# Two buffers for the self-attention stack, a new order of loads, setup and steady work, and filler matrix products during the fill

**Trace summary.** The page is one execution under the profiler, slowest core; times in us unless marked ns, Lnnn a source line. Parts: engine busy times, 40 slices in busy tenths (PEclk is TensorE's granted clock), DMA queues, the critical chain, the costliest instruction groups (busy, mean ns, idle before and its releaser), DMA issues.

```text
span 548.0 us, 11188 instructions; the slowest of 8 cores (531.0 to 548.0 us)
## 1 busy us (share of the span) xinstructions
PE 467.4 (85%) x4408; PEld 379.7 (69%) x4408; DVE 357.4 (65%) x734; ACT 259.1 (47%) x478; POOL 154.5 (28%) x248
## 2 busy tenths in 40 slices
PE   3666978878799989899989989989898999869784
PEld 2455756666588777787778767877786778758573
DVE  3785476777775859667977787777756675734320
ACT  0223221223248644855395529542945466354543
POOL 0443051223223243315421533143312312311201
PEclk9795688789959999999999999998968899998898
DMA  7951213332405050404141414131312220220000
GB/s 220 322 152 31 68 48 99 79 79 69 117 22 126 17 145 17 127 21 126 41 121 28 129 37 99 32 96 50 78 41 60 69 69 12 59 67 2 16 5 21
DMA packets 45557, 41.31 MB, mean 75 GB/s; under 512 B 9888, under 2 KB 44064, under 8 KB 45120
## 3 DMA queue, kind: packets, MB, share of 16 engines
q1 hardware_dynamic: 30144, 28.00, 18.9%
q10 hardware_dynamic: 15360, 12.60, 9.4%
HBM read 12.51 MB, written 2.10 MB: 27 GB/s over the span
## 4 chain that ended last, share of the span: by engine, by line
PE 34%; DVE 16%; ACT 13%; ACTq 11%; issue 10%; SPq 8%; DMA 6%; POOL 3%; POOLq 0%; DVEq 0%
ACTq L1159 11%; PE sc L417 6%; SPq L279 5%; PE A L390 3%; PE A L391 3%; PE A L392 3%; ACT pt_c L1144 3%; DVE z_s L822 2%; PE C L390 2%; DMA stack_t_s<-parts_s 2%; DVE z_c L822 2%; ACT L1151 2%; DMA tqk<-in_ext 2%; ACT hid_x L1151 2%; PE C L391 2%
## 5 line engine op out<-in xcount | busy, mean ns | idle before, releaser
L417 PE MATMUL sc<-stack_t_s 64*128 64x128 f32 (+1 forms) x512 | 46.0, 302 | 6.4 <-DMA stack_t_s<-parts_s 6.1
L417 PEld LDWEIGHTS sc<-stack_t_s 64*128 64x128 f32 (+1 forms) x512 | 37.0, 204 | 18.6 <-issue 9.5
L417 PEld LDWEIGHTS sc<-stack_t_c 64*128 64x128 f32 (+1 forms) x512 | 34.9, 195 | 20.4 <-issue 16.1
L417 PE MATMUL sc<-stack_t_c 64*128 64x128 f32 (+1 forms) x512 | 43.5, 293 | 5.2 <-DMA stack_t_c<-parts_c 4.8
L822 DVE TENSOR_REDUCE z_s<-sc 128x8 fp32r<-128x1024 f32 x32 | 39.0, 1220 | 13.1 <-PE sc L406 13.0
L822 DVE TENSOR_REDUCE z_c<-sc 128x8 fp32r<-128x1024 f32 x32 | 38.9, 1214 | 10.1 <-PE sc L417 10.0
L1144 ACT ACTIVATE pt_s<-sc 128x1024 f32<-128x1024 f32 x32 | 32.3, 1023 | 22.8 <-PE sc L406 22.7
L1144 ACT ACTIVATE pt_c<-sc 128x1024 f32<-128x1024 f32 x32 | 32.4, 1027 | 11.4 <-PE sc L417 6.8
L1332 POOL TENSOR_TENSOR qkf_s<-tqk,consts 128x512 f32<-128x512 f32 x16 | 20.8, 1299 | 53.1 <-DVE tqk L808 36.2
L1332 POOL TENSOR_TENSOR qkf_c<-tqc,consts 128x256 f32<-128x256 f32 x16 | 13.6, 850 | 66.2 <-DVE tqc L808 66.1
L1338 POOL TENSOR_TENSOR rstd<-rstd,mhalf 128x1 f32<-128x1 f32 x48 | 29.5, 615 | 3.8
(11 more groups left out here) (283 smaller groups left out, 1413.2 us busy)
## 6 DMA issues: line engine op xcount, KB each, us to landing
stack_t_s<-parts_s ACTq DMA_DIRECT2D x96, 64.0 KB, 2.2
stack_t_s<-parts_s SPq DMA_DIRECT2D x96, 64.0 KB, 2.2
stack_t_c<-parts_c SPq DMA_DIRECT2D x96, 64.0 KB, 2.2
stack_t_c<-parts_c ACTq DMA_DIRECT2D x96, 64.0 KB, 2.3
rows_in<-in_x SPq DMA_DIRECT2D x16, 128.0 KB, 2.6
xt_f<-in_x_t SPq DMA_DIRECT2D x16, 128.0 KB, 2.3
rows_in<-in_ctx_t SPq DMA_DIRECT2D x16, 128.0 KB, 2.3
out<-o_out SPq DMA_DIRECT2D x16, 128.0 KB, 2.0
```

The source lines that it names most:

```text
L417: mm = pe.matmul(sc[:, r, g * P:(g + 1) * P], a, b, start=(g == 0), stop=(last and g == G - 1), skip_group_check=True)
```

**Starting point.**

| quantity | before |
|---|---|
| median of 3 runs | 545.49 us (544.68 to 547.34) |
| profiled execution, its own time | 549.83 us |
| profiled core's span (core 4, the slowest) | 548.0 us |
| spans of the eight cores in it | 531.0 to 548.0 us |
| TensorE products busy | 467.4 us, 85% of the span, 4408 products |
| TensorE weight loads busy | 379.7 us, 69% |
| VectorE busy | 357.4 us, 65% |
| ScalarE busy | 259.1 us, 47% |
| GpSimd busy | 154.5 us, 28% |
| mean granted clock of TensorE, by core | 0.903 (core 4) to 0.941 (core 3) |

**Task.**

```python
def layer(x, y):
    h = ln1(x)
    q, k, v = rope((h @ wq + bq) / 4), rope(h @ wk + bk), h @ wv + bv
    x = x + softmax(causal(q @ k.T)) @ v @ wo + bo          # per head
    h = ln2(x)
    q, k, v = rope((h @ cq + bcq) / 4), rope(y @ ck + bck), y @ cv + bcv
    x = x + softmax(q @ k.T) @ v @ co + bco                 # no mask
    h = ln3(x)
    return x + gelu(h @ w1 + b1) @ w2 + b2
x = layer(x, ctx)
attn = softmax(x @ ctx.T)                                   # one head, 256 features
out = tanh(concat([x, attn @ ctx]) @ W + b) + x
```

**Modification.**

- The self-attention stack gets two buffers, and the cross-attention stack keeps one. The fixed rows are written into all three.
- Of the 12 copies of a tile, the four that need only the high parts (`sdas`, `sdac`, both halves at once) become steps of their own on SyncE, which wait for the high parts. The other eight are four on SyncE (half 0) and four on ScalarE (half 1). Semaphores no longer alternate by tile.
- The order of the loads, of the setup, of the bank choices and of all steps on all five engines is new. The bias of q and k is a load of its own, and the load of the cross-attention weights comes later.
- TensorE gets 124 filler products of 512 columns (`warm`) and 10 of 128 columns (`warm0`), which write the bank C0 before it has real use. They stand between its steps from the setup to the first feed-forward product.
- Some explicit waits move from one step to another (expc1, y_c, pvc0, ct_hi, xres_s).

The diff, cut to its core; the orders of VectorE, ScalarE and GpSimd change in the same way and are left out but for a few lines.

```diff
 R = 4
 RC = 8
 RT = 2
-NB = {'cw': 4, 'vaug_s': 3, 'vaug_c': 4, 'xres_s': 2, 'xres_c': 4, 'x3t': 1}
+NB = {'stack_s': 2, 'stack_c': 1, 'cw': 4, 'vaug_s': 3, 'vaug_c': 4, 'xres_s': 2, 'xres_c': 4, 'x3t': 1}
 EPS = 1e-5
 NEG = -3.0e38
 AFTER = -float(2 ** 100)
...
 SETUP = {
-    "pe": ("cm_sqk", "nb_sqk", "nb_cq", "cm_cq", "nb_sv", "cm_sv", "fold1", "fold2", "bf1m"),
-    "dve": ("init", "reps", "masks", "cen_sqk", "ext", "b_sqk", "lo_sqk", "b_cq", "cen_cq", "b_sv", "cen_sv", "lo_cq", "vbt", "lo_sv", "lo_f2", "b_out", "b_f1", "lo_f1"),
-    "act": ("hi_sqk", "hi_cq", "hi_sv", "hi_f2", "sc_f1", "hi_f1"),
-    "pool": ("hi_ckv", "lo_ckv", "hi_t2", "lo_t2"),
+    "pe": ("cm_sqk", "nb_sv", "cm_sv", "nb_sqk", "fold1", "fold2", "nb_cq", "cm_cq", "bf1m"),
+    "dve": ("init", "reps", "masks", "cen_sqk", "ext", "lo_f2", "cen_sv", "b_sv", "lo_sqk", "b_sqk", "vbt", "lo_sv", "b_out", "b_cq", "cen_cq", "lo_cq", "b_f1", "lo_f1"),
+    "act": ("hi_f2", "hi_sqk", "hi_sv", "hi_cq", "sc_f1", "hi_f1"),
+    "pool": ("hi_t2", "lo_t2", "hi_ckv", "lo_ckv"),
 }
...
-        stack_t = {c: sb(f"stack_t_{c}", [P, 2, 2, G, P], F32R) for c in "sc"}
+        stack_t = {c: ring(f"stack_t_{c}", [P, 2, 2, G, P], NB["stack_" + c], F32R) for c in "sc"}
+
+        def stack(c, t):
+            return stack_t[c][t % NB["stack_" + c]]
+
...
+            def l_bq_(t):
+                sp.dma_start(bias_rows[:, 0:2, :].rearrange("p a n -> p (a n)"), d["rows"][0:2 * E].partition_broadcast(P)).then_inc(ld["bq"], 16)
+
             def l_bias_(t):
-                sp.dma_start(bias_rows[:, :, :].rearrange("p a n -> p (a n)"), d["rows"].partition_broadcast(P)).then_inc(ld["bias"], 16)
+                sp.dma_start(bias_rows[:, 2:, :].rearrange("p a n -> p (a n)"), d["rows"][2 * E:].partition_broadcast(P)).then_inc(ld["bias"], 16)
 
...
-                    for qk in range(2):
-                        sp.dma_start(stack_t[c][3:P:4, qk, :, :, :].rearrange("p h g q -> p (h g) q").bitcast(F32),
-                                     extra[:, 2 * i + qk, :].unsqueeze(1).broadcast_to([2 * HD, PAIRS, P]).bitcast(F32)).then_inc(ld["rows"], 16)
+                    for tile in stack_t[c]:
+                        for qk in range(2):
+                            sp.dma_start(tile[3:P:4, qk, :, :, :].rearrange("p h g q -> p (h g) q").bitcast(F32),
+                                         extra[:, 2 * i + qk, :].unsqueeze(1).broadcast_to([2 * HD, PAIRS, P]).bitcast(F32)).then_inc(ld["rows"], 16)
...
-            def stacks(c, half, t, landed):
-
+            def high_rows(c, t, landed):
+                for x in range(4):
+                    sp.dma_start(stack(c, t)[0:P:4, :, x // 2, 2 * (x % 2):2 * (x % 2) + 2, :].rearrange("p a g q -> p a (g q)").bitcast(F32),
+                                 parts[c][32 * x:32 * x + 32, 0:4:2, :].bitcast(F32)).then_inc(landed, 16)
+
+            def sdas_(t):
+                sp.wait_ge(s["h_s"], t + 1)
+                high_rows("s", t, sd_sa)
+
+            def sdac_(t):
+                sp.wait_ge(s["h_c"], t + 1)
+                high_rows("c", t, sd_ca)
+
+            def mixed_rows(c, half, t, landed):
                 for x in (2 * half, 2 * half + 1):
-                    for part, of in enumerate((slice(0, 4, 2), slice(1, 3), slice(0, 4, 3))):
-                        sp.dma_start(stack_t[c][part:P:4, :, half, 2 * (x % 2):2 * (x % 2) + 2, :].rearrange("p a g q -> p a (g q)").bitcast(F32),
-                                     parts[c][32 * x:32 * x + 32, of, :].bitcast(F32)).then_inc(landed[t % 2], 16)
+                    for part, of in ((1, slice(1, 3)), (2, slice(0, 4, 3))):
+                        sp.dma_start(stack(c, t)[part:P:4, :, half, 2 * (x % 2):2 * (x % 2) + 2, :].rearrange("p a g q -> p a (g q)").bitcast(F32),
+                                     parts[c][32 * x:32 * x + 32, of, :].bitcast(F32)).then_inc(landed, 16)
 
             def sds0_(t):
                 sp.wait_ge(s["l_s"], t + 1)
-                if t >= 1:
-                    sp.wait_ge(s["p2s0"], t)
-                stacks("s", 0, t, sd_s0)
+                mixed_rows("s", 0, t, sd_s0)
 
             def sdc0_(t):
                 sp.wait_ge(s["l_c"], t + 1)
-                if t >= 1:
-                    sp.wait_ge(s["p2c0"], t)
-                stacks("c", 0, t, sd_c0)
+                mixed_rows("c", 0, t, sd_c0)
 
...
-            l_wqk_(0); l_par_(0); l_bias_(0); ldx_(1); l_wc_(0); l_cst_(0); ldx_(3); l_vb_(0); ldx_(0); ldxt_(0)
-            ldx_(2); l_wo_(0); sp.wait_ge(ld["wqk"], 16); l_wv_(0); l_ext_(0); ldc_(6); l_wf2_(0); l_wt2_(0)
-            l_wt1_(0); ldxt_(2); ldc_(7); ldxt_(1); sp.wait_ge(*setup("ext")); l_rows_(0)
-            sp.wait_ge(*setup("nb_sv")); ldc_(0); ldc_(1); sp.wait_ge(*setup("cm_sv")); ldc_(2); ldc_(4); ldc_(3)
...
+            ldxt_(1); l_wqk_(0); l_par_(0); ldxt_(0); l_cst_(0); l_wt1_(0); l_wv_(0); l_wf2_(0); ldxt_(2); l_wt2_(0)
+            l_ext_(0); ldx_(0); l_vb_(0); ldx_(2); l_bias_(0); l_wo_(0); l_bq_(0); sp.wait_ge(*setup("ext"))
+            l_rows_(0); l_wc_(0); ldc_(6); sp.wait_ge(*setup("lo_sv")); l_wf1_(0); sp.wait_ge(*setup("nb_cq"))
+            ldc_(0); ldx_(4); sp.wait_ge(*setup("cm_cq")); ldc_(2); ldc_(4); ldc_(1); ldc_(3); ldx_(1); ldc_(5)
+            ldxt_(3); ldc_(7); ldx_(3); sp.wait_ge(s["st1"], 2); ldx_(5); sdas_(0); ldxt_(4); sds0_(0); sdas_(1)
+            sds0_(1); ldxt_(5); zds_(0); sp.wait_ge(s["p2s0"], 1); sds0_(2); sp.wait_ge(s["p2s1"], 1); sdas_(2)
+            zds_(1); ldxt_(6); ldx_(6); sp.wait_ge(s["p2s0"], 2); sdas_(3); sds0_(3); zds_(2); ldxt_(7); sdac_(0)
+            sdc0_(0); sp.wait_ge(s["p2s0"], 3); sds0_(4); sp.wait_ge(s["p2s1"], 3); sdas_(4); zds_(3); ldx_(7)
+            zdc_(0); ldxt_(8); sp.wait_ge(s["p2s0"], 4); sds0_(5); zds_(4); sp.wait_ge(s["p2c0"], 1); sdc0_(1)
...
+            def warm0(count):
+                for _ in range(count):
+                    pe.matmul(C0[:, 0:P], vaug["c"][3][:, 0:P], vaug["c"][3][:, 0:P], start=True, stop=True,
+                              skip_group_check=True)
+
+            def warm(count):
+
+                for _ in range(count):
+                    pe.matmul(C0[:, :], w_hi["sqk"][:, 0, 0:P], w_hi["sqk"][:, 0, :], start=True, stop=True, skip_group_check=True)
...
             def p1s0_(t):
-                pe.wait_ge(sd_s0[t % 2], 96 * (t // 2 + 1))
-                scores("s", 0, False, False)
+                pe.wait_ge(sd_s0, 64 * (t + 1))
+                pe.wait_ge(sd_sa, 64 * (t + 1))
+                scores("s", t, 0, False, False)
                 diagonal_mask(0, mask_bf).then_inc(s["p1s0"], 1)
 
...
             def p2c0_(t):
-                pe.wait_ge(zd_c[t % 2], 64 * (t // 2 + 1))
-                scores("c", 0, True, True).then_inc(s["p2c0"], 1)
+                scores("c", t, 0, True, True).then_inc(s["p2c0"], 1)
 
             def p2c1_(t):
-                scores("c", 1, True, True).then_inc(s["p2c1"], 1)
+                pe.wait_ge(zd_c, 64 * (t + 1))
+                scores("c", t, 1, True, True).then_inc(s["p2c1"], 1)
...
-            pe.wait_ge(ld["wqk"], 16); pe.wait_ge(*setup("reps")); cm_sqk_(0); nb_sqk_(0); pe.wait_ge(ld["wc"], 16)
-            nb_cq_(0); pe.wait_ge(*setup("cen_sqk")); cm_cq_(0); pe.wait_ge(ld["wv"], 16)
-            pe.wait_ge(*setup("b_sqk")); nb_sv_(0); pe.wait_ge(*setup("b_cq")); cm_sv_(0)
-            pe.wait_ge(*setup("cen_cq")); qk_(0); pe.wait_ge(*setup("b_sv")); fold1_(0); pe.wait_ge(*setup("vbt"))
-            pe.wait_ge(ld["wo"], 32); fold2_(0); pe.wait_ge(*setup("lo_sv")); vs_(0); pe.wait_ge(*setup("lo_ckv"))
-            kvc_(0); pe.wait_ge(s["v_s"], 1); pe.wait_ge(s["addqk"], 1); trs_(0); pe.wait_ge(ld["wf1"], 16)
...
+            pe.wait_ge(*setup("reps")); pe.wait_ge(ld["wqk"], 16); cm_sqk_(0); warm0(8); pe.wait_ge(ld["wv"], 16)
+            nb_sv_(0); cm_sv_(0); warm0(2); pe.wait_ge(*setup("hi_sqk")); warm(14); nb_sqk_(0)
+            pe.wait_ge(*setup("b_sv")); fold1_(0); warm(11); pe.wait_ge(*setup("vbt")); pe.wait_ge(ld["wo"], 32)
+            fold2_(0); warm(1); qk_(0); pe.wait_ge(ld["wc"], 16); nb_cq_(0); pe.wait_ge(*setup("b_out")); cm_cq_(0)
+            pe.wait_ge(s["tqk"], 1); vs_(0); warm(5); pe.wait_ge(ld["wf1"], 16); pe.wait_ge(*setup("b_cq"))
+            bf1m_(0); pe.wait_ge(*setup("lo_ckv")); pe.wait_ge(s["ct_lo"], 1); kvc_(0); trs_(0)
+            pe.wait_ge(*setup("b_f1")); vs_(1); warm(4); pe.wait_ge(s["v_s"], 2); qk_(1); pe.wait_ge(s["v_c"], 1)
+            vcw_(0); warm(6); pe.wait_ge(s["ct_lo"], 2); vcw_(1); kvc_(1); pe.wait_ge(s["l_s"], 1); qk_(2)
+            pe.wait_ge(s["addqk"], 2); trs_(1); warm(1); pe.wait_ge(s["ct_lo"], 3); pe.wait_ge(s["v_c"], 2); vcw_(2)
+            pe.wait_ge(s["tqk"], 3); vs_(2); p1s0_(0); warm(7); p1s1_(0); pe.wait_ge(s["xt_lo"], 4); qk_(3); warm(2)
+            trs_(2); warm(6); p1s0_(1); warm(8); pe.wait_ge(s["maxs1"], 1); p1s1_(1); pe.wait_ge(s["maxs0"], 2)
```

(109 more changed lines are left out.)

564 lines of the change are left out of this document (267 added, 297 removed), and 20 rows, old and new, of tables (BANK_OF, names).

**Estimate beforehand.** TensorE bounds the kernel from 130 us on; before that, the chain of setup, VectorE steps and stack copies. Fill gains 8 + 4 + 3 - 6 = 9 us, steady part 1 us: 536 us, 8 times in 10 between 520 and 549.

**After the run.** The edit saved 5.9% of the run time.

| quantity | before | after |
|---|---|---|
| median | 546.01 us (544.68 to 547.34, 4 runs) | 517.61 us (512.48 to 523.19, 4 runs) |
| ratio, after to before | | 0.9414, 95% interval 0.9333 to 0.9494 |
| profiled execution, its own time | 549.83 us | 520.03 us |
| profiled core's span (the slowest) | 548.0 us, core 4 | 518.2 us, core 7 |
| TensorE products busy on it | 467.4 us, 85% | 476.1 us, 92% |

What follows compares the result with a forecast made beforehand.

Steps and rivals of the forecast that it cites:

- the worth of the new orders, in the fill and in the drain: Fill: 4 us from earlier loads and setup, 3 from copies and issues; steady part: 1 us; drain: nearly the same.
- earlier loads and setup: Fill, 0 to 130 us: loads and setup that come earlier give 4 us of gain.
- copies and issues: Fill: second stack buffer, high-part copies issued early, and four ScalarE issues per half in place of six give 3 us.
- the steady term: Steady part: the new order changes waits that are short already, for 1 us of gain.
- the terms of the fill and of the drain: Fill, 0 to 130 us: 9 us of gain in sum; drain: nearly the same.
- The clock and the filler: Fill: 8 us back from TensorE's low clock, which costs some 20 us, less 6 us for filler outlasting its hole.
- The strongest way to the other side: Fill's latency chain ignores TensorE's clock; filler delays products 15 us, steady part loses a few more: 550 us; slower 0.17.

**Why the prediction was wrong.**

The prediction had the direction right and the size wrong: it forecast 536 us, 9.5 us faster, with 520 us as its lower bound, and the kernel took 517.61 us, 28 us faster by the medians and 32 us by the ratio.

**The main cause.** The new orders of all five engines, in one piece with the second self-attention stack and the split copies that they are written for, make the kernel faster without any filler: with every filler product taken out it took 520.21 us against 546.13 (0.9547, interval 0.9467 to 0.9628). The filler makes it 0.9414 (0.9333 to 0.9494), 7 us more by the ratios, whose intervals just overlap. The copy scheme without the new orders is no gain: on the old orders two stacks alone took 544.12 us, the split alone 648.42 and both 569.31. The orders need the second stack, though. In the new one TensorE makes both first passes of tile 1 (`p1s0_(1)`, `p1s1_(1)`) before the second pass of tile 0 (`p2s0_(0)`), for which both tiles have to be in stacks at once. What the split, the setup or one engine's order is worth inside the new kernel stays open, as no run took one of them out of it.

**Where the time went.** A span is TensorE's work at full clock (busy time times granted clock), what a low clock adds to it, and idle time. Read in slices of 10 us, in us, as means of the cores named (for the changed kernel those that were not at 0.81):

| kernel | span | work | idle, to 200 | low clock, to 200 | idle, behind 200 | low clock, behind 200 |
|---|---|---|---|---|---|---|
| before, all cores | 538.1 | 424.3 | 42.9 | 24.9 | 38.5 | 7.5 |
| changed without filler, all cores | 513.0 | 422.3 | 35.4 | 18.1 | 30.9 | 6.1 |
| changed without filler, cores 0 to 5 | 513.6 | 422.4 | 35.4 | 17.9 | 31.0 | 7.0 |
| changed, cores 0 to 5 | 506.3 | 451.1 | 15.2 | 2.7 | 30.3 | 7.0 |
| before with filler, all cores | 530.0 | 450.9 | 23.2 | 9.2 | 38.1 | 8.6 |

**The step that failed: the worth of the new orders, in the fill and in the drain.** The prediction set down 7 us for them and the copies in the fill (4 from earlier loads and setup, 3 from copies and issues), 1 us in the steady part, and called the drain nearly the same. Without filler they gave 25 us of mean span. 14 us of it are in the first 200 us, twice the 7: idle time falls by 7.5 us and time lost to the low clock by 6.8. The prediction had left the whole return of the clock to the filler, but orders with fewer holes raise it by themselves (0 to 130 us: 0.88 as a mean of the cores without filler, 0.81 before). Behind 200 us 9 us are gained, 7.6 of them idle time, and 2 us are in the counted work. Cut at 400 us, 3 us fall to the steady part and 6 to the drain; as a cut at a fixed time holds other steps in each kernel, that border is rough. So the steady term was a small miss, and the terms of the fill and of the drain were the large ones. The same orders with tanh in place of gelu in both kernels repeat the split: 14 us to 200, 4 to 400 and 6 behind.

An order decides what is done in the fill and so what is left for the end. By 130 us the new orders have done 88.4 us of full-clock work and the old ones 74.4 (means of the cores), and the lead of 14 us is still 14 us at 200 us and 17 us at 400 us. The self-attention runs ahead: its second exponential of tile 4 stands at 120.38 us without filler and at 140.43 before (core 0). That of tile 8 in the kernel before and in the changed one without filler (start, length):

```profile
252.90 1.02 ACT L1144 ACTIVATE pt_s<-sc 128x1024 f32<-128x1024 f32 x1
```

```profile
202.04 1.02 ACT L1196 ACTIVATE pt_s<-sc 128x1024 f32<-128x1024 f32 x1 [0.27 <-PE sc L442]
```

That is 51 us earlier. The first pair of tiles leaves the feed-forward stage no earlier (181 and 188 us before, 188 and 197 us without filler), but the last tile does, at 505 instead of 528 us: the work done ahead is given back between those two points. How the time divides among fill, steady part and drain was read from the traces; no run had one of them alone.

**The earlier loads and setup, 4 us.** Not there as a shorter way to the first tile. The second exponential of tile 0, the first result of the fill, comes later, in the kernel before and in the changed one without filler:

```profile
61.33 1.02 ACT L1144 ACTIVATE pt_s<-sc 128x1024 f32<-128x1024 f32 x1
```

```profile
67.90 1.02 ACT L1196 ACTIVATE pt_s<-sc 128x1024 f32<-128x1024 f32 x1 [0.26 <-PE sc L442]
```

TensorE had nevertheless done more by then: 33.0 us of full-clock work at 60 us against 26.6 (means of the cores). What the order of the setup has in that no run shows alone.

**The clock and the filler, 8 us back less 6 us of cost.** The mechanism was right, and the net was larger, 7 us instead of 2: with filler in the old orders the kernel took 539.15 us (0.9873, interval 0.9790 to 0.9957). The term that was mis-sized is the clock. On cores 0 to 5 of the changed kernel the filler takes the time lost to a low clock from 24.9 to 9.7 us, 15 us back instead of 8. It adds 28.7 us of full-clock work and takes 20.9 us of idle time away, so that 8 us of it outlast their holes, near the 6 forecast. In the old orders it is the same: 15 us back, 27 us added, 20 us of idle time filled. That the 6 came near was luck, as the working before it was off: the prediction priced a product at 443 ns, the mean length of the nearest row, but such a mean holds the time in the pipeline, in which neighbours overlap. The 124 products and the 10 short ones added 28.7 us, 0.23 each, not 55 us. The Trainium skill, "TensorE: Matmul & The Clock Gate", section "Wait — 56ns, not 53.3ns?", has back-to-back products of 512 columns start 215.7 ns apart on a warm array; the 0.23 us of this trace is near it.

**The copies and issues, 3 us.** Too much for the buffer, and of the wrong sign for the split. The second stack by itself gave 0.9956 (0.9904 to 1.0009), though TensorE's wait for that stack fell from 6.7 to 2.8 us (means of the cores). The split by itself cost 102 us: SyncE, in whose one queue the high copies stand, waited 82.2 us on core 7 for the tile before to leave the stack. Only with the new orders did the two together come with a gain.

**Table loads, a rival that fell.** ScalarE's table loads fall from 39 to 21 with the new orders, and 20 more of them, most between exponentials, cost the changed kernel 20 us (533.56 us), which looked like the cause. With tanh in place of gelu in both orders, so that both have one load each, the old order took 543.22 us (0.9984, interval 0.9944 to 1.0024) and the new one without filler 518.16 us (0.9506, interval 0.9461 to 0.9551). The lead stays, so the loads are not the cause. The Trainium skill, "ScalarE: Activation LUTs", section "What ACT_TABLE_LOAD costs", gives about 1283 ns for a load, which these traces show too. What it costs the kernel hangs on where it stands: taking 38 out of the old order gave nothing that the interval sets apart from none, and 20 put between exponentials cost 1.0 us each.

**The strongest way to the other side,** that the fill is a chain of latencies and the filler pushes real products back by 15 us, did not happen: 8 us were pushed back, the clock gave 15, and on neither order did the filler cost time.

**What to carry to other kernels.**

A pipeline at 93% busy on its limiting engine in its middle can still have 5% in the order of its steps: look at the fill and the drain, and ask how much of the later work could already be done in the fill, before calling a new order neutral. A denser order also raises the clock, which is easily put down to filler alone. Buffers, splits of copies and orders come as one: each of the single edits on the old orders was worth nothing or cost up to 19%, and the whole won 4.5%. Price short filler products by the busy time that they add, not by the mean length of a pipelined one, and check a suspect that only correlates, such as a count of table loads, by taking it out of both kernels.
